# Gate scores as extra columns of existing products, xr normalised out of PSUM, and rows that carry mean and deviation

### What does this kernel compute?

```python
x = x + conv(ln_c(x))           # eps 1e-6
t = tokens(x)
t = t + ffn(ln_t(t))            # eps 1e-5

def conv(x):
    w = windows(x)                       # (windows, 49, 96)
    w = ln(w) * ln1_w + ln1_b
    h[i] = w[i] @ Bm + h[i - 1] @ A      # over the 49 positions
    xr = h @ Cm
    y = gelu((ln(xr) * ln2_w + ln2_b) @ W1 + b1) @ W2 + b2
    return xr + y

def ffn(x):
    scores = x @ gate_w + gate_b         # 4 experts
    p = softmax(scores), kept for the best two and divided by their sum
    return sum over experts e of p[e] * (gelu(x @ w1[e] + b1[e]) @ w2[e] + b2[e])
```

### What does the change do?

The gate scores of the second layer are linear in the row before its normalisation, up to its mean and deviation. So centred gate weights (`gate_w` less its mean over the channels) become four more columns of products that exist: of the input product and of `h @ Cm` (where they come by `c_aug`, with four columns that pass through), and of the down product. The residual's part is the input's score times the input's deviation (`dev_x`). The four sums ride through the same transposes and additions as the row, and `gate` multiplies them by the row's `rstd` and adds the bias. The transposes of the normalised row and the score product are gone from the first phase.

`xr` is no longer copied out of PSUM: statistics, residual and normalisation read it there, and ScalarE normalises it, between `gelu` 4 and `gelu` 5. On the tensor engine both state products (`from_state`, `from_input`) come ahead of the up products, and `sum_xr` ahead of the down products. VectorE adds the epsilons; GpSimd takes the power of two statistics in one instruction. A row carries 103 numbers: x2, four scores, mean, rstd, and its number; in the second phase VectorE normalises each block (`t_of_rows`) ahead of its transposes.

```diff
-COL_X2, COL_T, COL_BELOW, COL_ID = 0, C, 2 * C, 2 * C + EXPERTS
+CG = C + EXPERTS
+CGX = CG + EXPERTS
+
+
+COL_X2, COL_BELOW, COL_MEAN, COL_RSTD, COL_ID = 0, C, CG, CG + 1, CG + 2
 ROW = COL_ID + 1
...
+            def rstd_of_r(t):
+                pool.wait_ge(var_ok[LN_R], t + 1)
                 if t >= 2:
-                    pool.wait_ge(used, t - 1)
-                pool.tensor_scalar(var_eps[:, k, :], moment[:, k, :, 1], LN_SCALE[k], LN_EPS[k], ALU.mult, ALU.add).then_inc(
-                    var_ok[k], 1)
-                pool.wait_ge(var_ok[k], t + 1)
-                pool.tensor_tensor(rstd[:, k, t % 2, :], var_eps[:, k, :], neg_half[:, :], ALU.pow).then_inc(rstd_ok[k], 1)
+                    pool.wait_ge(xr_n_ok, t - 1)
+                pool.tensor_tensor(rstd_r[:, t % 2, :], var_eps[:, LN_R, :], neg_half[:, 0, :], ALU.pow).then_inc(rstd_r_ok, 1)
+
+            def rstd_of_x_and_t(t):
+
+                if tile(t):
+                    pool.wait_ge(var_ok[LN_X], t + 1)
+                if tile(t - 4):
+                    pool.wait_ge(var_ok[LN_T], t - 3)
+                if 2 <= t < TILES + 2:
+                    pool.wait_ge(x_n_ok, t - 1)
+                pool.tensor_tensor(rstd_xt[:, t % 2, :, :], var_eps[:, LN_X:, :], neg_half[:, :, :], ALU.pow).then_inc(rstd_xt_ok, 1)
...
-                if tile(p - 1):
-                    rstd_of(LN_T, p - 1, tn_ok)
-                if tile(p + 3):
-                    rstd_of(LN_X, p + 3, x_n_ok)
+                if tile(p + 1):
+                    rstd_of_r(p + 1)
+                if tile(p + 3) or tile(p - 1):
+                    rstd_of_x_and_t(p + 3)
                 if tile(p - 2):
-                    scatter(p - 2, (0, 1, 2))
-                if tile(p + 1):
-                    rstd_of(LN_R, p + 1, xr_n_ok)
-                if tile(p - 2):
-                    scatter(p - 2, (3, 4, 5, 6, 7))
+                    scatter(p - 2, range(SUBS))
...
+            def normalise_xr(t):
+                act.wait_ge(shift_r_ok, t + 1)
+                if t >= 1:
+                    act.wait_ge(xr_turned, t)
+                for s in range(SUBS):
+                    ins = act.activation(xr_n[:, s, :], mix_tok[:, s // HALF_SUBS, s % HALF_SUBS, 0:C], ACT.Identity,
+                                         scale=rstd_r[:, t % 2, s:s + 1], bias=shift_r[:, s:s + 1])
+                ins.then_inc(xr_n_ok, 1)
...
@@ -498,28 +531,25 @@
                     if p >= 1:
                         act.wait_ge(up_done, UNITS * p)
                     act.copy(y_hi[0:C, :], turn_ps[0:C, :]).then_inc(y_hi_ok, 1)
-                    gelu(p, 0)
-                    gelu(p, 1)
                 if tile(p + 2):
                     normalise_x(p + 2, 0)
                 if tile(r):
                     act.wait_ge(h_summed, r + 1)
                     if r >= 1:
                         act.wait_ge(xr_summed, r)
-                    act.copy(h_t[:, :], mix_ps[0:C, :]).then_inc(h_t_ok, 1)
+                    act.copy(h_t[:, :], mix_ps[0:CG, :]).then_inc(h_t_ok, 1)
+                if tile(p):
+                    gelu(p, 0)
+                    gelu(p, 1)
+                if tile(p + 2):
+                    normalise_x(p + 2, 1)
                 if tile(p):
                     gelu(p, 2)
                     gelu(p, 3)
-                if tile(p + 2):
-                    normalise_x(p + 2, 1)
-                if tile(p):
                     copy_y(p, 0)
                     gelu(p, 4)
-                if tile(p - 1):
-                    act.wait_ge(tn_turned, p)
-                    if p >= 2:
-                        act.wait_ge(scored, p - 1)
-                    act.copy(tn_t[0:C, :], turn_ps[0:C, :]).then_inc(tn_t_ok, 1)
+                if tile(r):
+                    normalise_xr(r)
                 if tile(p):
                     gelu(p, 5)
...
+            def in_stats(k, t, src):
                 for s in range(SUBS):
-                    ins = dve.bn_stats(stats[:, k, s, :], src[:, s, :])
+                    ins = dve.bn_stats(stats[:, k, s, :], src(s))
                 ins.then_inc(stats_ok[k], 1)
+
+            def variance(k, t, used):
                 dve.wait_ge(stats_ok[k], t + 1)
-                if t >= 1:
-                    dve.wait_ge(var_ok[k], t)
                 for s in range(SUBS):
                     ins = dve.bn_aggr(moment[:, k, s, :], stats[:, k, s, :])
                 ins.then_inc(moment_ok[k], 1)
-
-            def normalise(k, t, dst, src):
-                dve.wait_ge(rstd_ok[k], t + 1)
-                for s in range(SUBS):
-                    ins = dve.tensor_scalar(dst[:, s, :], src[:, s, :], moment[:, k, s, 0:1], rstd[:, k, t % 2, s:s + 1],
-                                            ALU.subtract, ALU.mult)
-                return ins
+                dve.wait_ge(moment_ok[k], t + 1)
+                if used[1] > 0:
+                    dve.wait_ge(*used)
+                dve.tensor_scalar(var_eps[:, k, :], moment[:, k, :, 1], LN_SCALE[k], LN_EPS[k], ALU.mult, ALU.add).then_inc(
+                    var_ok[k], 1)
+
+            def take_xr(t):
+                dst = x_xr[:, t % 2, :, :].rearrange("p (b s) c -> p b s c", b=2)
+                if t >= 2:
+                    dve.wait_ge(x2_ok, 2 * (t - 1))
+                dve.tensor_tensor(dst[:, :, :, C:CG], mix_tok[:, :, :, CG:CGX],
+                                  dev_x[:, t % DEV_RING, :].rearrange("p (b s) -> p b s", b=2).unsqueeze(3).to_broadcast(
+                                      [P, 2, HALF_SUBS, EXPERTS]), ALU.mult).then_inc(in_gate_ok, 1)
+                dve.tensor_tensor(dst[:, :, :, 0:C], mix_tok[:, :, :, 0:C],
+                                  x_in[:, t % X_RING, :, :].rearrange("p (b s) c -> p b s c", b=2), ALU.add)
+                dve.wait_ge(in_gate_ok, t + 1)
+                dve.tensor_tensor(dst[:, :, :, C:CG], mix_tok[:, :, :, C:CG], dst[:, :, :, C:CG], ALU.add).then_inc(x_xr_ok, 1)
+
+            def shift_of_r(t):
+                dve.wait_ge(rstd_r_ok, t + 1)
+                if t >= 1:
+                    dve.wait_ge(xr_n_ok, t)
+                dve.scalar_tensor_tensor(shift_r[:, :], in0=moment[:, LN_R, :, 0], scalar=-1.0, in1=rstd_r[:, t % 2, :],
+                                         op0=ALU.mult, op1=ALU.mult).then_inc(shift_r_ok, 1)
+
+            def shift_of_x(t):
+                if t >= 2:
+                    dve.wait_ge(x_n_ok, t - 1)
+                dve.scalar_tensor_tensor(shift_x[:, t % 2, :], in0=moment[:, LN_X, :, 0], scalar=-1.0, in1=rstd_xt[:, t % 2, 0, :],
+                                         op0=ALU.mult, op1=ALU.mult).then_inc(shift_x_ok, 1)
+                dve.tensor_tensor(dev_x[:, t % DEV_RING, :], var_eps[:, LN_X, :], rstd_xt[:, t % 2, 0, :], ALU.mult).then_inc(dev_ok, 1)
...
+                dve.tensor_tensor(rows[:, t % ROW_RING, s, COL_X2:COL_MEAN], tok_y, x_xr[:, t % 2, s, :], ALU.add).then_inc(x2_ok, 1)
...
+                dve.tensor_tensor(score[:, :, :], rows[:, r, :, COL_BELOW:COL_MEAN],
+                                  rstd_xt[:, t % 2, 1, :].unsqueeze(2).to_broadcast([P, SUBS, EXPERTS]), ALU.mult).then_inc(gate_step, 1)
+                dve.tensor_copy(rows[:, r, :, COL_MEAN], moment[:, LN_T, :, 0])
+                dve.tensor_copy(rows[:, r, :, COL_RSTD], rstd_xt[:, t % 2, 1, :])
+                after(1)
+                dve.tensor_tensor(score[:, :, :], score[:, :, :], gate_bias[:, :].unsqueeze(1).to_broadcast([P, SUBS, EXPERTS]),
+                                  ALU.add).then_inc(gate_step, 1)
+                after(2)
                 dve.tensor_reduce(top[:, :], score[:, :, :], AX_X, ALU.max).then_inc(gate_step, 1)
...
-                if tile(p - 1):
-                    add_x2(p - 1, 1)
                 if tile(p):
                     dve.wait_ge(y_hi_ok, p + 1)
                     dve.tensor_tensor(y_lo[:, :], turn_ps[0:C, :], f(y_hi[0:C, :]), ALU.subtract).then_inc(y_lo_ok, 1)
-                if tile(p - 2):
-                    positions(p - 2)
                 if tile(p - 1):
+                    add_x2(p - 1, 1)
                     dve.wait_ge(x2_ok, 2 * p)
-                    moments(LN_T, p - 1, rows[:, (p - 1) % ROW_RING, :, COL_X2:COL_T])
+                    in_stats(LN_T, p - 1, lambda s: rows[:, (p - 1) % ROW_RING, s, COL_X2:COL_BELOW])
+                    variance(LN_T, p - 1, (rstd_xt_ok, p + 3))
                 if tile(p + 3):
                     t = p + 3
                     dve.wait_ge(x_loaded[t % X_RING], 16 * (t // X_RING + 1))
-                    moments(LN_X, t, x_in[:, t % X_RING, :, :])
+                    in_stats(LN_X, t, lambda s: x_in[:, t % X_RING, s, :])
+                    variance(LN_X, t, (rstd_xt_ok, t))
                 if p == -3:
                     first_weights()
+                    centred_weights()
                 if p == -1:
                     later_weights()
-                if tile(p - 1):
```

(137 more changed lines are left out.)

110 lines of the change are left out of this document (60 added, 50 removed).

### What did one profiled run look like?

The page is one execution under the profiler, slowest core; times in us unless marked ns, Lnnn a source line. Parts: engine busy times, 40 slices in busy tenths (PEclk is TensorE's granted clock), DMA queues, the critical chain, the costliest instruction groups (busy, mean ns, idle before and its releaser), DMA issues.

```text
span 2181.2 us, 39083 instructions
## 1 busy us (share of the span) xinstructions
PE 2028.1 (93%) x10145; PEld 1437.0 (66%) x10145; DVE 1606.3 (74%) x6863; ACT 1465.5 (67%) x2529; POOL 1451.7 (67%) x1286
## 2 busy tenths in 40 slices
PE   3999999999999999999965999999999999999996
PEld 2656565666666666666644777777777777777775
DVE  5677777777777777777744777777777777777775
ACT  3555555545455555555523888988898888898895
POOL 2366666666666666666553777777777777777776
PEclk9999999999999999999976999999999999999998
DMA  4011111121112111111115666676667667666663
GB/s 161 28 54 58 54 50 62 49 63 47 63 47 63 50 60 52 58 54 44 40 43 188 202 215 206 199 216 207 203 207 211 206 201 213 203 207 214 208 203 94
DMA packets 120721, 272.89 MB, mean 125 GB/s; under 512 B 25702, under 2 KB 34303, under 8 KB 120500
## 3 DMA queue, kind: packets, MB, share of 16 engines
q1 hardware_dynamic: 85680, 209.91, 32.4%
q0 software_dynamic: 32000, 58.87, 7.7%
q10 hardware_dynamic: 2820, 1.61, 0.3%
HBM read 204.28 MB, written 66.98 MB: 124 GB/s over the span
## 4 chain that ended last, share of the span: by engine, by line
PE 52%; POOL 20%; DVE 20%; issue 6%; ACT 1%; DMA 1%; ACTq 0%; SPq 0%; POOLq 0%; DVEq 0%
POOL rstd L396 11%; POOL sorted_rows L405 7%; PE mix_ps L1035 7%; PE mix_ps L1033 6%; PE mix_ps L1034 6%; DVE xr_n L625 4%; PE up_ps L1019 3%; PE turn_ps L1019 3%; PE turn_ps L1020 3%; DVE stats L613 3%; PE up_ps L1020 3%; PE turn_ps L1021 3%; PE up_ps L1021 3%; PE tok_ps L1042 3%; DVE y_lo L701 3%
## 5 line engine op out<-in xcount | busy, mean ns | idle before, releaser
L436 POOL DMA_INDIRECT out<-out_sb,idx x412 | 423.8, 1029 | 263.9 <-DVE out_sb L832 155.4
L788 DVE TENSOR_TENSOR g_lo<-g,g_hi 128x512 fp32r<-128x512 f32 x618 | 420.3, 689 | 207.8 <-ACT g_hi L546 117.7
L405 POOL DMA_INDIRECT sorted_rows<-rows,pos x392 | 421.7, 1076 | 114.1 <-issue 99.9
L546 ACT CAST g_hi<-g 128x512 fp32r<-128x512 f32 x618 | 380.9, 616 | 13.1
L485 ACT ACTIVATE g<-up_ps 128x512 f32<-128x512 f32 x294 | 175.6, 597 | 253.3 <-PE up_ps L891 134.5
L425 POOL TENSOR_TENSOR ex<-euler,rows 128x16 f32<-128x16 f32 x103 | 311.9, 3028 | 14.2 <-DMA rows<-sorted_rows 13.0
L900 PE MATMUL y_ps<-g,d_raw 128*96 128x512 f32 x588 | 298.3, 602 | 0.2 <-ACT y_sb L492 0.2
L396 POOL TENSOR_TENSOR rstd<-var_eps,neg_half 128x8 f32<-128x8 f32 x147 | 248.6, 1691 | 12.2
L1033 PE MATMUL mix_ps<-g_hi,ew 128*96 128x512 f32 x618 | 244.5, 396 | 0.5 <-DVE g_lo L788 0.5
L1035 PE MATMUL mix_ps<-g_lo,ew 128*96 128x512 f32 x618 | 244.2, 395 | 0.0
L1034 PE MATMUL mix_ps<-g_hi,ew 128*96 128x512 f32 x618 | 244.0, 395 | 0.0
(11 more groups left out here) (159 smaller groups left out, 4426.7 us busy)
## 6 DMA issues: line engine op xcount, KB each, us to landing
ew<-expert_w SPq DMA_DIRECT2D x206, 384.0 KB
ew<-expert_w SPq DMA_DIRECT2D x206, 288.5 KB
rows<-sorted_rows SPq DMA_DIRECT2D x103, 394.0 KB
x_in<-in_x SPq DMA_DIRECT2D x49, 384.0 KB
out<-out_sb,idx POOLq DMA_INDIRECT x412
sorted_rows<-rows,pos POOLq DMA_INDIRECT x392
sorted_rows<-pad_rows SPq DMA_DIRECT2D x11, 394.0 KB, 10.4
expert_w<-w_hi SPq DMA_DIRECT2D x4, 192.0 KB, 2.6
```

The source lines that it names most:

```text
L405: pool.indirect_dma_start(out=sorted_rows[:, :], out_offset=bass.IndirectOffsetOnAxis(ap=pos[:, r, s:s + 1], axis=0), in_=rows[:, r, s, :] ...
L436: pool.indirect_dma_start(out=out_rows, out_offset=bass.IndirectOffsetOnAxis(ap=idx[:, r, s:s + 1], axis=0), in_=out_sb[:, r, s, :], in_of ...
L546: act.copy(g_hi[:, n % PART_RING, :], g[:, n % G_RING, :]).then_inc(hi_done, 1)
L788: dve.tensor_tensor(g_lo[:, n % PART_RING, :], g[:, n % G_RING, :], f(g_hi[:, n % PART_RING, :]), ALU.subtract).then_inc(lo_done, 1)
```

### How fast was the old version?

| | |
|---|---|
| time, median of 3 runs | 2178.2 us (2175.81 to 2178.84) |
| the profiled execution's own time | 2182.92 us |
| its span | 2181.2 us, granted TensorE clock 0.982 of full speed on average |
| PE, matmuls | busy 2028.1 us (93%), 10145 instructions |
| DVE, VectorE | 1606.3 us (74%), 6863 |
| ACT, ScalarE | 1465.5 us (67%), 2529 |
| POOL, GpSimd | 1451.7 us (67%), 1286 |
| DMA | 272.89 MB, mean 125 GB/s |

### What happened to the run time?

The edit saved 8.9% of the run time.

The changed kernel takes 1983.52 us (median of 4 runs, 1982.61 to 1983.56) against 2177.01 us for the kernel before: a ratio of 0.911, 95% interval 0.9094 to 0.9125, 193.5 us less. The forecast was 2041 us, range 1995 to 2095: the direction was right, and the gain was two fifths larger than the 137 us forecast, outside the range.

A forecast was written before the change was run, and what follows sets the result against it. The prediction took TensorE to bound both phases, with VectorE mostly keeping ahead in the second: 2178 us, less 147 in the first phase (49 tiles at 3.0), plus 10 in the second, gives 2041 us, range 1995 to 2095.

The forecast's parts named there:

- In the first phase TensorE bounds the time.: First phase: TensorE sets the 22.1 us from one tile's first up product to the next, idle for 0.85 and 0.54 us.
- TensorE's saving: First phase, each tile: eight row transposes (1.04 us) and sixteen score products (1.95 us) go, 3.0 us together, 147 us over 49.
- The wider products: First phase, TensorE: four or eight more columns on products that run anyway, counted as nothing.
- The idle time should stay near 1.4 us but move.: First phase, TensorE: idle time per tile stays near 1.4 us, at another place in the tile.
- The wait for y_lo: First phase, TensorE: the 0.54 us idle before the first up product goes, with both state products now ahead of the up products.
- ScalarE's normalisation of xr: First phase, between fifth and sixth gelu: eight instructions, about 3.1 us; the sixth down product waits for the gelu behind them.
- VectorE shouldn't bind.: First phase: VectorE loses two normalisations of 2.0 us and a copy, so it should not set the time.
- The second phase was charged 10 us: Second phase: 1.0 us more on VectorE per block, VectorE at 87%; 0.1 us charged in each of 103 blocks.
- 19.1 us a tile: First phase: forecast time of one tile after the change, against 22.1 us before.

### Why the gain was larger than forecast

The main cause of the measured 193.5 us is that the change shortened two things at once: a loop over VectorE and GpSimd that closes once a tile and had set the 22.1 us of a tile, and TensorE's own work, which stood close behind it at about 20.2 us (the tile of the changed kernel with that work put back). Either alone gives little. With TensorE's products (and ScalarE's copy between them) taken out of the kernel before and the loop left, the tiles in which TensorE's granted clock stayed at full speed still took 22.1 us, and the time was 2208.7 us, 32 us more. With three scatters taken out of the loop by GpSimd's order alone a tile took 21.1 us and the kernel 2134.2, 43 us less; with both, the tiles at full clock took 21.0 and the kernel 2141.9. The changed kernel also takes three pieces of work off VectorE (two normalisations and a copy) and puts the products that xr needs first. There TensorE is busy for 99% of the first phase, and each part that was tried is needed: with TensorE's work put back the changed kernel takes 2090.9 us (+107), with the products back in their old places, and two gelus on ScalarE ahead of its copy of the state again, 2110.3 (+127), with VectorE's work put back, the normalisation of xr from ScalarE among it, 2068.8 (+85). These add up to more than the gain, so they are conditions of it and not shares. What GpSimd's part of the change (its order, two powers in one instruction, shorter rows) is worth in the changed kernel was not tested.

Point by point:

- "In the first phase TensorE bounds the time." This was wrong. TensorE was busy for 94%, but the chain of waits of the kernel before, which the forecast did not use, runs for 20 of the tile's 22.1 us over VectorE and GpSimd, each busy for less than 77%, and with some 2.6 us of TensorE's work taken out a tile at the full clock was no shorter. By itself the saving that the forecast counted would have given nothing; it showed because the same change also shortened the loop, which the forecast did not price, so the right direction was in part luck. The Trainium skill, page Perfetto Trace Analysis, section Identifying the Most-Contended Engine, says that the matmul's busy share is not a good measure of how close one is to the roofline, the most that the engine could do. No run here measures that; what they show is that a busy share of 94% did not make TensorE the limit.
- TensorE's saving was put at 3.0 us a tile, the sum of two durations (1.95 and 1.04). Put back, the two pieces cost 2.6 us from start to start, and 2.2 us in time. The step was too large, in the other direction than the miss. The wider products, which were counted as nothing, cost little: the xr products took 1.85 us from start to start, against 1.75 before.
- "The idle time should stay near 1.4 us but move." This is the step that failed. The wait for y_lo went as forecast, but nothing took its place: the changed kernel has 0.17 us recorded as idle. With TensorE's work put back it ran without any idle time at 20.2 us a tile, so about 1.9 of the 22.1 us were waits that the loop had forced, the recorded 1.4 and some 0.5 more that the records of pipelined products don't show as idle. The other 2.2 us, from 20.2 to 18.0, are TensorE's work.
- The reason given for idle time that stays was that ScalarE's normalisation of xr, about 3.1 us between the fifth and the sixth gelu, would hold the sixth down product. It took 2.68 us, the sixth gelu started at 606.17 us in the changed kernel's trace, and the last two down products (606.12 to 607.84) ran without a gap, since the sixth up product, eight transposes of x, four of y and the fifth down product stand between. xr_n came early enough only because its products had been moved forward: in their old places TensorE waited 1.51 us for that gelu.
- "VectorE shouldn't bind." Right for the changed kernel, but the forecast took VectorE's relief for a side effect. It was a condition: with the work put back VectorE was busy for 92% and the tile 1.7 us longer.
- The second phase was charged 10 us for VectorE's new normalisation, with VectorE at 87%. It measured 3.2 us and 88%: right in kind, small in size.

Together: 19.1 us a tile were forecast and 18.0 measured, some 53 us over 49 tiles; the second phase adds 6.8. These two make 60 us, against the 57.5 between 2041 and 1983.5.

### What carries over to other kernels?

Where several engines are each busy for 65 to 95%, follow the chain of waits once around a tile before pricing a change: work taken off the busiest engine pays only as far as the loop through the others gets shorter too. An instruction that nobody waits for (here three scatters) costs time when it stands in order ahead of one on the loop; moving it is cheap and is found in the chain. A change that cuts the engine and the loop at once should be credited with the idle time as well.

### What did the runs show of the hardware?

Taking work off TensorE can lower its clock. With TensorE's products out of the kernel before, it stood idle for 3.3 us a tile. Behind that wait the granted clock fell in many tiles, though not in all, to half, 1.2 GHz in place of 2.4 (0.50 from 619.30 to 622.60 us): the state products then took 3.39 us in place of 1.88, and the tile 23.0 us in place of 22.1. The mean over 200 to 900 us was 0.92. As the tiles that kept the clock took 22.1 us, like those of the kernel before, it is the clock that made this run longer. With the scatters moved as well, a wait of 2.3 us was enough (0.50 from 603.30 to 606.70 us, state products 3.57 us, mean 0.96). In the changed kernel with the old order of the state products, where the longest wait shown was 1.5 us, the mean was 1.00 and the clock fell twice in that stretch (0.50 from 440.50 to 443.80 and from 792.10 to 795.30 us). The Trainium skill, page TensorE: Matmul & The Clock Gate, Part 1, says that the clock falls back to 1.2 GHz when TensorE has been idle; the first of these runs agrees, with 0.50 behind a wait of 3.3 us.

ScalarE took 2.68 us for eight 128 x 96 normalisations that read PSUM, and 1.53 us for four that read SBUF: 0.34 against 0.38 us each. Raising 16 columns to a power on GpSimd in one instruction took 2.89 us, against 1.67 us for 8.
